# A fixed order of each attention round on TensorE: score pair, value product of two rounds back, score pair, then maximum work

**Profile.** One profiled execution on the slowest core, in us unless ns is written; L12 is line 12 of the kernel. 1 busy time (PEld: TensorE's weight loads), 2 busy tenths in 40 slices (PEclk: granted clock), 3 DMA queues, 4 the chain that ended last, 5 costly groups with the idle time before them and its releaser, 6 DMA issues. The chain is left out here.

```text
span 3351.8 us, 42504 instructions
## 1 busy us (share of the span) xinstructions
PE 2664.7 (80%) x13744; PEld 1187.7 (35%) x13744; DVE 2069.8 (62%) x4525; ACT 1345.0 (40%) x2598; POOL 237.9 (7%) x709
## 2 busy tenths in 40 slices
PE   7577787789999967887787887767488877878775
PEld 4233232335656532222222222334143333433334
DVE  6576746605454457777878775385556666666637
ACT  2165646541111104656766666311033333333441
POOL 0113121310000000000000000000010100101000
PEclk9598958869999976989989898687567778877888
DMA  7303030000000060003030000016711421511100
GB/s 231 42 2 39 2 39 2 2 16 1 0 0 13 0 166 11 1 5 35 1 39 1 1 1 1 13 61 220 144 46 42 65 55 43 88 37 48 36 26 26
DMA packets 73816, 134.06 MB, mean 40 GB/s; under 512 B 11384, under 2 KB 31096, under 8 KB 70008
## 3 DMA queue, kind: packets, MB, share of 16 engines
q1 hardware_dynamic: 73592, 131.34, 17.7%
HBM read 89.88 MB, written 40.37 MB: 39 GB/s over the span
## 5 line engine op out<-in xcount | busy, mean ns | idle before, releaser
L1070 ACT ACTIVATE PF<-PS 128x512 f32<-128x512 f32 (+3 forms) x2368 | 1220.1, 561 | 1278.8 <-PE PS L917 684.8
L1295 DVE TENSOR_REDUCE MP<-PS 128x2 f32<-128x1024 f32 x704 | 848.2, 1224 | 309.0 <-PE PS L874 307.9
L917 PE MATMUL PS<-QFR,KFR 50*128 50x512 f32 (+3 forms) x2304 | 594.7, 512 | 376.5 <-ACT PF L1070 375.6
L944 PE MATMUL PS<-PF,VG 128*32 128x512 f32 (+3 forms) x5120 | 707.0, 638 | 1.1 <-POOL PF L681 1.1
L874 PE MATMUL PS<-KFR,QFR 48*128 48x512 f32 (+3 forms) x2304 | 578.2, 504 | 115.0 <-DVE MP L1283 49.0
L917 PEld LDWEIGHTS PS<-QFR,KFR 50*128 50x128 f32 x2304 | 247.4, 211 | 811.0 <-ACT PF L1070 730.1
L874 PEld LDWEIGHTS PS<-KFR,QFR 48*128 48x128 f32 x2304 | 252.1, 217 | 549.4 <-issue 235.9
L1283 DVE CUSTOM_DVE_ANT_0 JUNK<-PS,WC 128x512 bf16<-128x512 f32 (+3 forms) x384 | 207.1, 577 | 148.6 <-PE PS L874 113.4
L747 PE MATMUL PS<-WAR 128*128 128x512 f32 (+3 forms) x880 | 267.2, 437 | 17.5 <-DVE HT L1222 16.9
L681 POOL TENSOR_SCALAR_AFFINE_SELECT PF<-PF 128x128 f32<-128x128 f32 x512 | 147.1, 294 | 1329.9 <-ACT PF L1070 1323.5
L742 PE MATMUL PS<-HT,WA 128*128 128x512 f32 x512 | 221.1, 592 | 0.0
(11 more groups left out here) (123 smaller groups left out, 1686.1 us busy)
## 6 DMA issues: line engine op xcount, KB each, us to landing
MASKS<-rope_scores SPq DMA_DIRECT2D x56, 256.0 KB, 3.1
WC<-rope_scores SPq DMA_DIRECT2D x56, 256.0 KB, 3.1
rope_scores<-HT SPq DMA_DIRECT2D x28, 256.0 KB, 2.5
QFR<-parts_a_q SPq DMA_DIRECT2D x18, 256.0 KB, 12.6
KFR<-parts_a_k SPq DMA_DIRECT2D x18, 256.0 KB, 14.2
QFR<-parts_b_q SPq DMA_DIRECT2D x18, 256.0 KB, 12.6
KFR<-parts_b_k SPq DMA_DIRECT2D x18, 256.0 KB, 14.4
QFR<-parts_c_q SPq DMA_DIRECT2D x18, 256.0 KB, 13.8
```

The source lines that it names most:

```text
L917: ins = mm(bank(4 + (n + h) % RING2, CH - off), k, QS[rows, o + c * CH + off:o + (c + 1) * CH], start=True, stop=not rope)
L944: ins = mm(PS[32 * j:32 * j + 2 * DH, 7 * CH + t0:7 * CH + t1], V, PT[:, u % SETS, j, t0:t1], start=first, stop=last, tile_position=(0, 32 ...
L1070: sc.activation(PT[:, u % SETS, j, off:CH], bank(4 + n % RING2, CH - off), ACT.Exp).then_inc(L.exp_done, 1)
L1295: ins = v.reduce_max(dst, src, AX.X)
```

**Timings so far.**

| what | us |
|---|---|
| median of 3 runs | 3363.28 |
| lowest, highest | 3314.42, 3411.32 |
| the profiled execution's own time | 3353.55 |
| its span | 3351.8 |
| PE busy | 2664.7 (80%) |
| DVE busy | 2069.8 (62%) |
| ACT busy | 1345.0 (40%) |
| PE idle ahead of L917, put down to ACT | 375.6 |
| mean granted TensorE clock | 0.836 |

**Computes.**

```python
# layer a (causal, masked scores are zero and stay in the softmax)
scores = einsum('bthd,bshd->bhts', q, k) * tril(ones)
out = einsum('bhts,bshd->bthd', softmax(scores / T ** 0.5), v)
# layer b (all positions; two softmax arguments joined into one)
score = softmax(attn1 - lam * attn2, axis=-1)
out = einsum('bhts,bshd->bthd', score, v)
# layer c (causal, with a rotary part of width 64 shared by all heads)
scores = (q.k + (qr.kr)[:, None]) / sqrt(DH + 64);  masked to -inf
out = einsum('bhts,bshd->bhtd', softmax(scores), v)
```

**Change tried.** The plan becomes a list of rounds. A round goes through the letters of `ROUND = "spsm"`: a score pair, the value product of two units back, the other score pair, and then all the maximum work that is due. The cost estimates that set how much maximum work is due per round change as well, the test of what is due takes half of the next job's cost, and the transpose of a finished chunk comes 1.5 instead of 6.0 cost units after its end. The value product could be cut in several parts by more letters "p"; with one it is issued as before. The instructions themselves and their number stay the same.

```diff
--- before.py
+++ after.py
@@ -147,15 +147,26 @@
                 chunk_end[c] = sum(x[0] for x in ones)
         total = sum(x[0] for x in ones)
 
-        twos = []
+        rounds = []
         for u in range(self.n_unit + LAG):
-            if u < self.n_unit and self.units[u][0] != "m":
-                cost = 6 if self.rope and u not in self.added else 1.5
-                twos += [(cost * width(u), ("score", u, r)) for r in range(PAIRS)]
-            if u >= LAG:
-                k = u - LAG
-                at = len(twos) - 1 if twos[-1][1][:2] == ("score", u) else len(twos)
-                twos.insert(at, (4.3 * width(k) if self.units[k][0] == "s" else 6.0, ("pv", k)))
+            parts, p, r = [], 0, 0
+            scored = u < self.n_unit and self.units[u][0] != "m"
+            for token in ROUND:
+                if token == "m":
+                    parts.append((0.0, None))
+                if token == "s":
+                    if scored:
+                        cost = (1.1 if self.rope and u not in self.added else 0.25) * width(u)
+                        parts.append((cost, ("score", u, r)))
+                    r += 1
+                if token == "p":
+                    if u >= LAG:
+                        k = u - LAG
+                        cost = 1.2 * width(k) if self.units[k][0] == "s" else 1.2
+                        parts.append((cost / ROUND.count("p"), ("pv", k, p)))
+                    p += 1
+            rounds.append(parts)
+        twos = [x for parts in rounds for x in parts if x[1]]
         whole = sum(x[0] for x in twos)
         start, run = {}, 0.0
         for cost, step in twos:
@@ -175,28 +186,33 @@
 
             steps, late, run, given, at = [], [], 0.0, 0.0, 0
             work = total + NC * (SAVE_WORK + OTR_WORK)
-            for cost, step in twos:
-                while at < len(ahead) and given < (run + cost / 2) / whole * work:
-                    given += ahead[at][0]
-                    steps.append(ahead[at][1])
-                    at += 1
-                if step[0] == "score" and step[1] in self.chunk_first and step[2] == 0:
-
-                    need = ("mtr", self.chunk_first.index(step[1]), 0)
-                    while need in [s for _, s in ahead[at:]]:
-                        given += ahead[at][0]
-                        steps.append(ahead[at][1])
-                        at += 1
-                if late and late[0][0] <= run:
-                    steps.append(late.pop(0)[1])
-                    given += OTR_WORK
-                steps.append(step)
-                run += cost
-                if step[0] == "pv" and step[1] in self.chunk_last:
-                    c = self.chunk_last.index(step[1])
-                    steps.append(("save", c))
-                    given += SAVE_WORK
-                    late.append((run + 6.0, ("otr", c)))
+            for parts in rounds:
+                size, seen = sum(x[0] for x in parts), 0
+                for cost, step in parts:
+                    if step is None:
+                        seen += 1
+                        while at < len(ahead) and given + ahead[at][0] / 2 < (run + size * seen / ROUND.count("m")) / whole * work:
+                            given += ahead[at][0]
+                            steps.append(ahead[at][1])
+                            at += 1
+                        if late and late[0][0] <= run:
+                            steps.append(late.pop(0)[1])
+                            given += OTR_WORK
+                        continue
+                    if step[0] == "score" and step[1] in self.chunk_first and step[2] == 0:
+
+                        need = ("mtr", self.chunk_first.index(step[1]), 0)
+                        while need in [s for _, s in ahead[at:]]:
+                            given += ahead[at][0]
+                            steps.append(ahead[at][1])
+                            at += 1
+                    steps.append(step)
+                    if step[0] == "pv" and step[1] in self.chunk_last and step[2] == ROUND.count("p") - 1:
+                        c = self.chunk_last.index(step[1])
+                        steps.append(("save", c))
+                        given += SAVE_WORK
+                        late.append((run + 1.5, ("otr", c)))
+                run += size
             steps += [s for _, s in ahead[at:]]
             return steps + [s for _, s in late]
         rest = [(x, s + (0,)) for x, s in ones[n_lead:]]
@@ -207,6 +223,7 @@
 KEPT = 16
 SLOTS = 2
 AR_RING = 5
+ROUND = "spsm"
 SAVE_WORK, OTR_WORK = 1.0, 0.8
 MARGIN = 0.04
 CHAIN_NEG = 2
@@ -937,13 +954,18 @@
                             pe.wait_ge(L.mask_done, group * L.n_mask + (L.mask_no[u] + HG))
                         else:
                             pe.wait_ge(L.exp_done, group * L.n_exp + (L.exp_no[u] + HG))
-                        pieces = [(off, CH)] if kind == "s" else [(i * P, (i + 1) * P) for i in range(BPC)]
-                        for i, (t0, t1) in enumerate(pieces):
+                        half = (CH - off) // ROUND.count("p")
+                        pieces = [(off + half * step[2], off + half * (step[2] + 1))]
+                        if kind != "s":
+                            pieces = [(i * P, (i + 1) * P) for i in range(BPC) if i * ROUND.count("p") // BPC == step[2]]
+                        for t0, t1 in pieces:
                             for j in range(HG):
+                                i = t0 // P
                                 V = VG[:, sb_, j, :] if kind == "s" else (FG if kind == "e" else VG)[:, BPC * c + i, j, :]
                                 ins = mm(PS[32 * j:32 * j + 2 * DH, 7 * CH + t0:7 * CH + t1], V, PT[:, u % SETS, j, t0:t1],
-                                         start=first, stop=last, tile_position=(0, 32 * j), skip_group_check=True)
-                        ins.then_inc(L.pv_done, 1)
+                                         start=first and step[2] == 0, stop=last, tile_position=(0, 32 * j), skip_group_check=True)
+                        if step[2] == ROUND.count("p") - 1:
+                            ins.then_inc(L.pv_done, 1)
 
             def attention(L):
                 pe.wait_ge(d_free, D_COUNT[L_KEY[L.name]])
```

**Outcome.** The edit cost 1.3% of the run time.

The changed kernel takes 3383.17 us (median of 10 runs, 3361.81 to 3404.3) against 3358.07 us before (10 runs). The ratio is 1.0127, with a 95% interval of 1.0071 to 1.0182: slower by 1.3%, where 3240 us were forecast. The ratio compares means and leaves out three executions before that lay more than 1.5% above their kernel's fastest; over all ten each, the medians differ by 0.7%. The profiled execution took 3367.1 us with a span of 3365.2 us, 13.4 us more than the span before; the ratio, which rests on more executions, is the better measure of the size.

The account below looks back on a forecast made before the run. The prediction took a loop between TensorE and ScalarE to bound the rounds, with VectorE as floor. Gains of 95 us (layer b) and 35 (a) less 5 (c) made 125 us: 3363 - 125 = 3238, predicted as 3240 us, range 3140 to 3340.

Parts of the forecast that it names:

- a value product just fits between the score pairs: Layer b: only the value product (1.07 us) is left between the score pairs and just fits behind the first exponential.
- a round of layer b takes 2.6 to 2.7 us: Layer b: estimated time of a round after the change, where the two rounds shown before average 3.01 us.
- this gives 80 to 105 us over the 256 rounds of layer b, about 95: Layer b: shorter rounds save 80 to 105 us over 256 rounds; with VectorE as the floor, about 95 us.
- three jobs on two slots lose something: Layer b: rounds that are given three jobs on two slots lose some of the gain; no size given.
- Layer a, taken at 35 us: Layer a: same loop as layer b with 176 smaller rounds, taken to gain 35 us.
- layer c loses 5 us: Layer c: PE and ACT have slack and rotary rounds are long; three-job bursts wait for VectorE, 5 us lost.
- The hazard: Layer c: three maximum jobs in a burst wait for VectorE; taken as 5 us lost.
- The case against the forecast: Layer c loses 140 us, b gains only 30, a nothing: 3473 us; slower by over 2% was given 0.07.
- a slower result was held improbable: Whole kernel: slower by over 2% was given a chance of 0.07, within 2% 0.21.
- Its first half: Layer c, case against: bursts of three or more maximum jobs hold TensorE at the two slots; no separate size.
- Its second: Layer c, case against: VectorE's additions for the next scores queue behind the maximum jobs; no separate size.

**Why the prediction was wrong.**

**The main cause.** The change as a whole is slower by 1.3% because layer c loses 108 us, more than layers a and b gain (at most 45 us each). Layer c loses because all maximum work of a round, and the transpose that needs its last result, stand at one place behind the second score pair. With the same cost estimates, the same number of jobs in each round, and that work given out at three places of the round in layer c, c took 836.0 us, as before the change, where the changed kernel has 944.0 us. In those two executions layers a and b took the same to within 5 us, so the difference is c's own. That kernel took 3265.18 us where the one before took 3321.32 on the same chip (ratio 0.9807, 0.9705 to 0.9909).

**How the 108 us are made up.** In layer c TensorE's idle time rises from 160 to 222 us, and its busy time from 676 to 722 us on the same matmuls. A second profiled execution of the changed kernel repeats both (218 and 722 us); with the work at three places they are 148 and 688 us. The idle part is waits for VectorE: at slots that were not free (6.7 to 50.1 us ahead of maximum matmuls) and at the transpose of the negated maxima, which now stands right behind the last maximum job that it needs (9.8 to 33.3 us). The busy part goes with a granted clock of 0.73 instead of 0.78; with the two levels of 1.2 and 2.4 GHz that is about 54% of 944 us at the lower one against 44% of 836 us. A value product of eight matmuls is seen at 1.06 us at the full level and at 1.93 us at the lower. The Trainium skill ("TensorE: Matmul & The Clock Gate", Part 1: The HAM clock gate) says that the array's slow state is the default and activity releases it; by that rule more idle time should go with a lower clock. The two profiled executions agree (idle 19% and clock 0.78 before, 23.5% and 0.73 after), but other rows do not: layer b in its old order was idle 19% too, at 0.89, and in another execution it ran at 0.95 with the same idle time (163 and 165 us). So the share of idle time does not settle the clock, and no run here held the clock fixed; why the busy part of the loss arose stays open.

**That a value product just fits between the score pairs, and a round of layer b takes 2.6 to 2.7 us: right.** The median of the regular rounds of layer b (two maximum jobs, no transpose) went from 3.09 us to 2.61 us, and ScalarE's exponentials are what TensorE waits for no more (146.9 to 30.1 us in layer b).

**That this gives 80 to 105 us over the 256 rounds of layer b, about 95: too large by half or more; it measured 44.6 us against the profiled execution before, and 10 against another execution of the same layer in its old order (819.3 us).** TensorE's idle time in b fell by 47 to 49 us. The step multiplied a saving per regular round by all rounds. A group of 64 rounds holds 8 rounds with three maximum jobs, which went from 26.3 to 34.0 us in sum, and 4 with a transpose of the maxima, from 15.5 to 18.7 us; 4 with an output's transposes went from 18.6 to 19.1 us and the 48 others from 152.3 to 130.4 us (means of the first three groups, the two profiled executions). So 21.9 us were won per group and 11.4 given back. The waits that came in are 38 us at the slots and 19 us at the transposes of the maxima over the whole layer. That three jobs on two slots lose something was said, and was given no number. Layer a, taken at 35 us, gave 45 against one execution before and 19 against the other, so the 35 is neither borne out nor refuted. The cost estimates changed together with the order, and in layers a and b no run tells the two apart.

**That layer c loses 5 us: this is the step that turned the result; c lost 108.** The hazard was named (three jobs in a burst wait for VectorE), and called small because both engines had slack on average. The slack of an average is no place for a burst: VectorE was busy 61% of the stage before and 54% after, and TensorE stood all the same: 58 times, for 50.1 us in all, at a slot that was not free, and 14 times, for 33.3 us, at the transpose of the maxima. The case against the forecast had a mechanism (bursts at two slots and additions queuing behind them, c losing 140 us, b gaining 30) and a slower result was held improbable. Its first half is seen in these waits. Its second is not needed for the loss: without any additions on VectorE the new order was 132 us longer in c than the old one, against 108 with them. Neither half had the 46 us of longer busy time in it.

**Is it only that bursts are longer than the slots?** No. With exactly two maximum jobs in each round of layer c, at the same single place, TensorE's wait ahead of maximum matmuls was gone, but it waited for the negated maxima (39.1 us) and for ScalarE (148.9 us) instead, and was idle in c for 213 us, against 222. That kernel took 3317.2 us, as the kernel before (ratio 1.0032, 0.9972 to 1.0092); with the work at three places it took 3265.18 us on the same chip. How the loss divides between the slots, the transposes, ScalarE's waits and the clock stays open.

**Did the denser layers a and b cost layer c anything?** Nothing of the size of the loss: with the old plan back in c alone and the new one in a and b the kernel took 3279.96 us against 3321.32 us before (ratio 0.9805, 0.9704 to 0.9906), and TensorE's idle time in c was 155 us, as with the old order throughout (160).

**What to carry to other kernels.**

Where one in-order engine feeds several others through small rings, filler work helps in the waiting place only up to the depth of its ring; what stands behind it in the queue waits for the ring, not for its own input. So fix the order of short uniform rounds, spread filler in long ones, and keep a step that needs the last result of a burst away from the burst. Price a change of order stage by stage and by kind of round: a saving read from a regular round is not the stage's average round. And compare a stage over several executions, by idle and busy time apart, before its gain is written down: here the idle time repeated within a few us, and the busy time of the same matmuls did not.

**What the runs showed of the hardware.**

- Taking 153 us of additions off VectorE in layer c (510 to 357 us busy) went with a fall of TensorE's busy time there from 676 to 548 us, with the same matmuls and the order before, while the granted clock rose from 0.78 to 0.96. More of the 214 us by which c became shorter was faster matmuls (128 us) than less waiting (86 us). A part of that belongs to the execution: in layer b, where nothing was changed, the same two executions had 691 and 654 us busy at 0.89 and 0.95.
- The idle time of TensorE in a stage repeats from execution to execution, the granted clock less so. Layer b in its new order was idle for 114 to 116 us in six executions of five kernels, at granted clocks of 0.86 to 0.90 and with 694 to 722 us busy.
- The Trainium skill ("Trainium Kernel Development and Optimization", Performance Expectations) calls matmul busy time a bad measure of how close a kernel is to its roof. The traces agree that it is no fixed cost of the work: the same matmuls of layer c were busy for 548 to 722 us, at granted clocks of 0.96 to 0.73.
